# A first-layer burst moved 16 slots on, out of the shortest query block

**Profile.** The page is one execution under the profiler, slowest core; times in us unless marked ns, Lnnn a source line. Parts: engine busy times, 40 slices in busy tenths (PEclk is TensorE's granted clock), DMA queues, the critical chain, the costliest instruction groups (busy, mean ns, idle before and its releaser), DMA issues.

```text
span 4492.9 us, 85645 instructions; the slowest of 8 cores (4466.6 to 4492.9 us)
## 1 busy us (share of the span) xinstructions
PE 3793.0 (84%) x30679; PEld 1942.5 (43%) x30679; DVE 1944.6 (43%) x2466; ACT 2012.7 (45%) x2950; POOL 1131.4 (25%) x750
## 2 busy tenths in 40 slices
PE   3467898899778988899888899899978999989978
PEld 1223444444444443444435454444434544444446
DVE  3352535634334463653324264463433446364410
ACT  2334454454334545455443444555434454544421
POOL 4342222211323231121124232221232323102010
PEclk6578999999899999999989999999989999999989
DMA  5679985655677675456467677555466776644344
GB/s 113 119 154 197 198 185 145 150 167 128 162 180 183 184 163 162 136 144 168 116 178 196 184 175 156 151 159 154 129 155 186 197 185 160 170 125 128 126 117 150
DMA packets 701279, 711.40 MB, mean 158 GB/s; under 512 B 495844, under 2 KB 610564, under 8 KB 668104
## 3 DMA queue, kind: packets, MB, share of 16 engines
q1 hardware_dynamic: 609480, 504.55, 44.4%
q0 software_dynamic: 54528, 117.46, 11.2%
q10 hardware_dynamic: 36864, 83.90, 6.9%
HBM read 504.45 MB, written 117.44 MB: 138 GB/s over the span
## 4 chain that ended last, share of the span: by engine, by line
PE 63%; DVE 9%; DMA 8%; ACT 8%; issue 7%; SPq 3%; POOL 2%; ACTq 1%; DVEq 0%; POOLq 0%
PE ps_f L961 15%; PE ps_t L934 10%; PE ps_f L934 10%; PE ps_s L813 7%; PE ps_t L840 6%; DVE mcol L1108 6%; PE ps_pv L874 4%; PE ps_t L844 4%; ACT p_t L1210 4%; PE ps_l L879 3%; DMA mrow<-mst 2%; DMA xl<-x2s 2%; PE ps_s L898 1%; DMA x2T<-x2h 1%; DMA k_s<-kst 1%
## 5 line engine op out<-in xcount | busy, mean ns | idle before, releaser
L1108 DVE TENSOR_REDUCE mcol<-ps_s 128x2 f32<-128x1024 f32 (+3 forms) x1280 | 1362.6, 1065 | 1187.8 <-PE ps_s L813 710.9
L1210 ACT ACTIVATE p_t<-ps_t 128x1024 bf16<-128x1024 f32 (+3 forms) x1280 | 1148.3, 897 | 1578.8 <-PE ps_t L844 828.5
L961 PE MATMUL ps_f<-wst,hT 128*128 128x256 bf16 x8192 | 1041.9, 278 | 0.0
L961 PEld LDWEIGHTS ps_f<-wst,hT 128*128 128x128 bf16 x8192 | 759.9, 99 | 282.8 <-issue 163.3
L813 PE MATMUL ps_s<-k_sb,qT 64*128 64x512 bf16 (+3 forms) x2560 | 473.3, 362 | 252.3 <-DVE mcol L1108 219.4
L840 PE MATMUL ps_t<-mrow,aux_w 64*128 64x512 bf16 (+3 forms) x2560 | 473.0, 357 | 197.2 <-DMA mrow<-mst 104.7
L934 PE MATMUL ps_f<-x2T,wst 128*128 128x512 bf16 x2048 | 482.5, 390 | 62.6 <-DMA x2T<-x2h 53.6
L1145 DVE TENSOR_REDUCE ms<-sq 128x16 f32<-128x1024 bf16 x120 | 146.5, 1221 | 861.8 <-ACT vtok L1228 861.8
L844 PE MATMUL ps_t<-qT,k_sb 64*128 64x512 bf16 (+3 forms) x2560 | 475.4, 355 | 1.5 <-issue 1.5
L934 PE MATMUL ps_t<-x2T,wst 128*128 128x512 bf16 x2048 | 463.9, 379 | 13.2 <-ACT hT L1298 13.2
L874 PE MATMUL ps_pv<-p_t,v_sb 128*64 128x512 bf16 (+3 forms) x2560 | 470.6, 369 | 0.0
(11 more groups left out here) (128 smaller groups left out, 2889.6 us busy)
## 6 DMA issues: line engine op xcount, KB each, us to landing
wst<-w_s SPq DMA_DIRECT2D x240, 1024.0 KB, 6.1
xp<-x POOLq DMA_DIRECT2D x128, 256.0 KB, 5.4
x2s<-xp POOLq DMA_DIRECT2D x128, 256.0 KB, 3.5
xl<-x2s SPq DMA_DIRECT2D x64, 512.0 KB, 4.9
xr<-x2s SPq DMA_DIRECT2D x64, 512.0 KB, 8.0
y<-xr SPq DMA_DIRECT2D x64, 512.0 KB, 4.9
xln<-x POOLq DMA_DIRECT2D x62, 512.0 KB, 5.8
v_s<-vtok SPq DMA_DIRECT2D x64, 256.0 KB, 2.9
```

What stands on the lines that cost most here:

```text
L961: i = t.matmul(ps_f[:, tc * 256:(tc + 1) * 256], hT[:, kc * 512 + tc * 128:kc * 512 + (tc + 1) * 128], wst[c % RING][:, kc % 16 * 256:(kc ...
L1108: v.tensor_reduce(out=mcol[n % 2][:].rearrange("p (s c) -> p s c", c=4)[:, 2 * qt:2 * qt + 2, k], in_=ps_s[:].rearrange("p (h c) -> p h c" ...
L1210: a.activation(out=p_t[tb_n % 4][:].rearrange("p (h q) -> p h q", q=512)[:, :, q0:512], in_=ps_t[:].rearrange("p (h q) -> p h q", q=512)[: ...
```

**Old kernel.**

| | before |
|---|---|
| median of 3 runs | 4501.36 us (4488.98 to 4505.71) |
| profiled execution | 4494.76 us |
| its spans, 8 cores | 4466.6 to 4492.9 us |
| granted TensorE clock | 0.943 to 0.947 |
| TensorE busy | 3793.0 us, 84% of the span |
| VectorE, ScalarE, GpSimd busy | 43%, 45%, 25% |
| chain that ended last | PE 63%, DVE 9%, DMA 8%, ACT 8%, issue 7% |

**Reference program.**

```python
def _L0_attn_ref(x, ...):                      # per head: low-rank q, k, v from the same 64 columns
    q = rms_norm(xh @ W_DQ.T @ W_UQ.T); q = concat([q, q @ W_QR.T])
    k_c, v_c = split(xh @ W_DKV.T @ W_UKV.T)
    k = concat([rms_norm(k_c), xh @ W_KR.T])
    attn = softmax(q @ k.T * HD ** -0.5 + causal)
    return (attn @ v_c) @ W_O.T
def _L0_ffn_ref(x, w1, b1, w2, b2):
    return gelu(x @ w1 + b1) @ w2 + b2
x = x + _L0_attn_ref(_layernorm(x), ...)       # x: (32, 2048, 1024) float32
x = x + _L0_ffn_ref(_layernorm(x), ...)
```

**Patch.**

`short(w)` names the first window of the second, third and fourth sequence. At slot 20 of such a window there are only the 16 projections, each followed by a second-layer group or an eviction. The burst of first-layer groups comes at slot 4 of the next window. `first_slot(f)` gives the slot of a burst, and the credit's rate is computed up to it (50 groups where that interval holds a short window, since some go between the projections). The cap on the credit rises from 4 to 6. In a short window the four staging tiles of `x2T` are 5 slots apart and no longer 2.

```diff
+def short(w):
+    return w % NB == 0 and 0 < w < NW
+
+def first_slot(f):
+    return 32 * (f + 2) + 4 if short(f + 1) else 32 * (f + 1) + BURST
...
-            credit = min(credit + fill, 4)
+            credit = min(credit + fill, 6)
...
-        if s == BURST:
+        if s == BURST and short(w):
+            for u in range(16):
+                yield "project", (w + 1) * 4 + u // 4, u % 4
+                if evict is not None:
+                    yield ("evict",) + evict
+                    stores.append([evict, 3])
+                    evict = None
+                elif q < 64:
+                    yield "second", first - 1, q
+                    q += 1
+                    if q % 16 == 0:
+                        evict = first - 1, q // 16 - 1
+        elif s == BURST or gs == first_slot(first):
...
-                if hc % 2 == 1 and w + 1 < NW:
+                if hc % 2 == 1 and s == BURST and w + 1 < NW:
                     yield "project", (w + 1) * 4 + hc // 8, hc // 2 % 4
...
-                steps = sum(steps_in(g)[2] for g in range(gs + 1, gs + 33))
-                fill = (66 if first < NW - 1 else 44) / steps
+                steps = sum(steps_in(g)[2] for g in range(gs + 1, first_slot(first) + 1))
+                fill = (44 if first >= NW - 1 else 50 if short(first + 1) else 66) / max(steps, 1)
...
 def ffn_tile_at(g, k):
     w, s = divmod(g, 32)
-    tc, r = divmod(s - 9 - k, 2)
+    if short(w):
+        tc, r = divmod(s - 9 - {0: 0, 2: 4, 3: 5, 5: 7}[k], 5)
+    else:
+        tc, r = divmod(s - 9 - k, 2)
```

**After the run.** Slower: a run takes 1.2% more time than it did.

The changed kernel is slower: 4549 us against 4501 us (medians of three runs each). The measured ratio, which is not taken from these two medians, is 1.0117 with a 95% interval of 1.0088 to 1.0147. The forecast was 4491 us, between 4455 and 4525.

The account below looks back on a forecast made before the run. Latency, not TensorE, was taken to bound the three transitions. Gains of about 11 us less losses of 5 and 3 us gave 3 us per transition, some 10 us in all: 4491 us, between 4455 and 4525.

Parts of the forecast that it names:

- No matrix work is removed, so only idle time and low clock can change: At the three transitions: the matrix work stays the same, so any gain or loss is idle time or low clock.
- The burst no longer waits for its input, about 6 us gained: At each transition the moved burst no longer stands behind x2T, whose last transfer takes 5.74 us.
- The stretch that had 10.68 of 15 us busy at a clock of 0.77 becomes full, 5 us gained: Next block after the move: 64 second-layer groups fill 16 slots, making the thin stretch full; 5 us gained per transition.
- Projections with second-layer groups between them take 20 us at full clock, 25 us at the low one, 5 us lost: The 16 projections outside the burst: 20 to 25 us of wall time for about 18 us of work; 5 us lost.
- The way from the last projection to the last key loses 3 us: From 1271 to 1317: keeps its 46 us, with fewer second-layer groups and two normalisations on GpSimd; 3 us lost.
- what the thinner rate costs in the window before: Window ahead of each transition: the prediction had no term; it named fewer second-layer groups only after the projections.
- The way to slower that was named, delayed keys and missing filler, 12 us per transition: Normalisations and transposes delay keys, missing filler is paid in full: about 12 us per transition, 4530 us; chance of slower 0.18.

**Why the prediction was wrong.**

The forecast was 10 us faster; the kernel became about 50 us slower. **The main cause is that the change takes TensorE work from where it covered round trips through single buffers, and it does so twice at each of the three transitions.** The 16 projections, out of the burst, stand in a stretch of 31.4 us with 9.4 us of idle TensorE. And the second-layer groups for that stretch are saved up from the attention before it, where TensorE then waits 7.0 us more. With the saving alone the kernel took 1.0051 times the time of before (10.0 us per transition); with the projections taken out as well, and the burst still in its old place, 1.0121 times (21.1 us). The full change measured 1.0117 times (18.4 us). The move of the burst and the spread staging together gave back 2.7 us per transition; with the staging 2 slots apart the move gave 5.7 us, by the trace of one execution each.

- *No matrix work is removed, so only idle time and low clock can change.* Right. Of the 18.4 us per transition 13.0 us are idle TensorE (74.3 us before, 87.3 us after), and the other 5.4 us are a longer busy time of the same matmuls, at a mean granted clock of 0.941 where it was 0.948. The idle time adds up from 7.1 us less in front of the moved burst, 7.0 us more in the window before, 9.4 us among the projections and 3.3 us from there to the last key. By what TensorE waits for, the row maxima of VectorE grew most, from 16.6 to 25.0 us per transition, over several stretches.
- *The burst no longer waits for its input, about 6 us gained.* Right: 7.1 us of waiting for `x2T` stood ahead of the moved burst, and none of it is left there; a wait of 1.6 us for the last eviction stands there instead.
- *The stretch that had 10.68 of 15 us busy at a clock of 0.77 becomes full, 5 us gained.* Right for that place (14.28 of 15 us at full clock) and wrong as a term of the sum. The slots between the last key and the moved burst became as thin as the old ones had been: 8.5 us idle in 23.9 us. Both parts together have 17.1 us of idle time, and the stretch had 16.8 us before.
- *Projections with second-layer groups between them take 20 us at full clock, 25 us at the low one, 5 us lost.* This step failed by size: 9.4 us are idle, and taking the projections out cost 11.1 us per transition by itself. The round was counted as a second-layer group of 0.93 us beside a ScalarE eviction of 0.87 us. The trace after shows a serial round trip: two projections in 3.8 us, with VectorE's 1.23 us sum over the squares in it, since there is one buffer for the squares. The stretch took 31.4 us. With a second buffer for the squares the stretch fell to 27.2 us and the transition by 3.3 us.
- *The way from the last projection to the last key loses 3 us.* Right: 42.7 us before, 45.7 us after. With the staging put back to 2 slots it took 39.8 us, but the slots up to the projections took 2.8 us more.
- *Missing altogether: what the thinner rate costs in the window before.* This step failed too: the sum put it at nothing. The forecast thinned the filler only behind the projections, in the short window, which is not bound by TensorE. But the groups are spread from one burst to the next, and that interval also covers the 44 steps that are left of the longest window; there a second-layer group is what TensorE does while ScalarE takes the exponentials. In the first 140 us of the interval its idle time rose from 13.4 to 20.4 us, of which 4.2 us are waits for the exponentials and 2.0 us for the row maxima. Up to slot 20, 25 of the 64 groups were taken out, 23 us at 0.93 us each: 13 in the window before and 12 in the short one. With the same rate, and the staging as before, the attention up to slot 20 ended only about 11 us earlier, the wait for `x2T` not counted (196.4 us against 214.9 less 7.1 us); behind the first 140 us its idle time, without that wait, rose by only 2 us.
- *The way to slower that was named, delayed keys and missing filler, 12 us per transition.* 18.4 us were measured, and the place was another: the way to the keys cost 3 us, and the two costs above some 10 us each.

The steps add up only roughly. With the saving alone, 4.3 us more than before also appear in the attention after the keys, where its list of work is that of the kernel before, but for five second-layer groups that the higher cap puts one step earlier. What makes them was not tried and stays open.

**What to carry to other kernels.**

Filler between the steps of a pipeline through single buffers is worth most where it covers a wait, and a group that is saved for a later place may be taken from such a wait. Before a piece of work is taken out of a dense stretch, write down its whole round trip, engine by engine, with the buffer that each step must get back: here 3.8 us for two projections, which two first-layer groups of 3.6 us had hidden. Here 7 us of waiting for an input were cheaper than two stretches that lost some 10 us each.

**What the runs showed of the hardware.**

VectorE's sum over squares reads bfloat16 from SBUF and takes 1.22 us for 1024 elements a partition, as long as its maximum over 1024 float32 elements in PSUM (1.225 us). The smaller type bought nothing here. The Trainium skill, "VectorE: DVE Perf Modes", section "The perf-mode tier table (the rule you actually need)", lists a `tensor_reduce` as running in the 1x mode for bf16 and fp32 in SBUF and for anything in PSUM; by that rule the two would be about equal, and this trace agrees with 1.22 and 1.225 us.

Within the projections the same group of eight second-layer matmuls takes two durations, at two granted clocks, as the timeline of the changed kernel's TensorE shows (start, duration, engine, line, shapes, and the idle time ahead in brackets):

```profile
1211.03 0.34 PE L926 MATMUL ps_s<-wqkv,xT 64*128 64x192 bf16 x4 [1.02 <-ACT vtok L1256]
1212.49 0.34 PE L926 MATMUL ps_s<-wqkv,xT 64*128 64x192 bf16 x4 [1.11 <-ACT vtok L1256]
1215.00 0.60 PE L982 MATMUL ps_f<-b2r,bias_w 64*128 64x512 bf16 x2 [2.17 <-DVE xr L1180]
1215.53 1.89 PE L989 MATMUL ps_f<-wst,hT 128*128 128x256 bf16 x8
...
1219.35 1.05 PE L989 MATMUL ps_f<-wst,hT 128*128 128x256 bf16 x8
```

The windows view of the two groups (stretch, length, busy of PE, PEld, DVE, ACT, POOL, PE clock, DMA share, GB/s):

```profile
1215.50:1217.40 1.90, 1.90 (x12) 1.09 (x12) 0.00 (x0) 0.00 (x0) 0.00 (x0) 0.50 0.00 0
1219.30:1220.40 1.10, 1.10 (x12) 0.70 (x8) 0.85 (x1) 0.10 (x1) 0.00 (x0) 1.00 0.51 108
```

After three waits of 1.0, 1.1 and 2.2 us the group took 1.89 us at a granted clock of 0.50, and two projections later 1.05 us at 1.00; these are the two clock levels, 1.2 and 2.4 GHz. So idle time in this stretch was followed by a slower group as well. From the last projection to the last key the mean granted clock was 0.81, where the kernel before had 0.89 from the burst's end to the last key.
